# Attention over all pixels: denominators in column tiles, inverses spread by row tiles, x updated in place

**Profile.** The page is one execution under the profiler, slowest core; times in us unless marked ns, Lnnn a source line. Parts: engine busy times, 40 slices in busy tenths (PEclk is TensorE's granted clock), DMA queues, the critical chain, the costliest instruction groups (busy, mean ns, idle before and its releaser), DMA issues. The chain is left out here.

```text
span 5009.9 us, 127251 instructions
## 1 busy us (share of the span) xinstructions
PE 4596.1 (92%) x40360; PEld 3462.1 (69%) x40360; DVE 3458.7 (69%) x6123; ACT 2839.4 (57%) x5148; POOL 2727.3 (54%) x2842
## 2 busy tenths in 40 slices
PE   2799999559966999999999999998899999999999
PEld 2799999448865888888888888887544444444444
DVE  7355455456764777777777777776777777777777
ACT  1112122566653666666666666665467777777777
POOL 4000000129932888888888888887344444444444
PEclk9999999779987999999999999999899999999999
DMA  0557575766624555555555555554845555555555
GB/s 5 166 168 214 155 213 172 317 271 222 224 75 140 172 170 178 165 179 167 175 172 169 178 164 179 169 174 143 268 152 204 215 184 201 200 202 201 195 205 187
DMA packets 740809, 915.30 MB, mean 183 GB/s; under 512 B 45047, under 2 KB 686712, under 8 KB 703608
## 3 DMA queue, kind: packets, MB, share of 16 engines
q1 hardware_dynamic: 740732, 914.33, 54.9%
HBM read 636.05 MB, written 278.13 MB: 182 GB/s over the span
## 5 line engine op out<-in xcount | busy, mean ns | idle before, releaser
L1727 POOL TENSOR_TENSOR qz<-q,inv_den 128x512 f32<-128x512 f32 x512 | 649.5, 1268 | 699.6 <-ACT inv_den L1714 699.6
L1268 PE MATMUL mid_ps<-toeplitz,u 128*128 128x256 f16 x6144 | 758.4, 273 | 0.5 <-issue 0.5
L1280 PE MATMUL y_ps<-toeplitz,mid 128*128 128x256 f16 x6144 | 754.5, 273 | 0.6 <-DVE mid L1361 0.6
L1201 POOL TENSOR_TENSOR v_norm<-v,channel_scalars 128x512 f32<-128x512 f32 x512 | 532.3, 1040 | 388.2 <-DVE v L1354 388.1
L1268 PEld LDWEIGHTS mid_ps<-toeplitz,u 128*128 128x128 f16 x6144 | 580.8, 98 | 115.8 <-issue 51.3
L1280 PEld LDWEIGHTS y_ps<-toeplitz,mid 128*128 128x128 f16 x6144 | 601.1, 98 | 70.4 <-DVE mid L1361 0.8
L1354 DVE SCALAR_TENSOR_TENSOR v<-field_ps,channel_scalars,xin 128x512 f32<-128x512 f32 x512 | 384.4, 751 | 344.4 <-PE field_ps L1254 339.0
L1216 POOL TENSOR_TENSOR u<-v_norm,u 128x512 f16<-128x512 f32 x512 | 592.3, 1157 | 40.1
L1324 ACT ACTIVATE conv_junk<-xout 128x512 f32<-128x512 f32 x512 | 322.6, 630 | 502.5 <-DVE xout L1372 502.5
L1740 DVE TENSOR_SCALAR q_relu<-q_ps,layer_biases 128x512 f32<-128x512 f32 x512 | 384.3, 751 | 306.8 <-ACT q_exp L1704 306.5
L1682 PE MATMUL den_ps<-q,w_den 128*128 128x512 f32 x1024 | 529.5, 599 | 8.9 <-DVE q L1750 8.7
(11 more groups left out here) (260 smaller groups left out, 8479.4 us busy)
## 6 DMA issues: line engine op xcount, KB each, us to landing
quad<-in_x SPq DMA_DIRECT2D x512, 256.0 KB, 3.8
xin<-in_x SPq DMA_DIRECT2D x512, 256.0 KB, 3.8
x<-xout SPq DMA_DIRECT2D x512, 256.0 KB, 3.4
att_in<-x SPq DMA_DIRECT2D x128, 1024.0 KB, 6.8
out<-att_out SPq DMA_DIRECT2D x128, 1024.0 KB, 4.8
w_row<-in_w SPq DMA_DIRECT2D x32, 2048.0 KB, 10.8
toeplitz<-kernel_parts SPq DMA_DIRECT2D x128, 384.0 KB, 3.9
sample_rows<-x SPq DMA_DIRECT2D x32, 1024.0 KB, 5.9
```

Of the source, the lines that this page charges most:

```text
L1201: return nc.gpsimd.tensor_tensor(out[:].rearrange("p t w -> p (t w)"), v[k % 4][:].rearrange("p t w -> p (t w)"), by, ALU.mult)
L1268: last = nc.tensor.matmul(ps_m[k % 2][:, m, :], u[k % 2][:, f, t, P * m:P * (m + 1)], matrix_rows(j, 0, g, t), start=t == 0 and (f, g) == ...
L1280: last = nc.tensor.matmul(ps_y[k % 2][:, m, :], mid[k % 2][:, f, t, P * m:P * (m + 1)], matrix_rows(j, 1, g, t), start=t == 0 and (f, g) = ...
L1727: nc.gpsimd.tensor_tensor(qz[k % 4][:], q[k % 4][:], inv_den[k % 2][:], ALU.mult).then_inc(scaled, 1)
```

**Old kernel.**

| | before |
|---|---|
| time, median of 3 | 5038.81 us |
| profiled execution, its own time | 5011.69 us |
| its span | 5009.9 us |
| TensorE matmul busy | 4596.1 us (92%) |
| VectorE busy | 3458.7 us (69%) |
| ScalarE busy | 2839.4 us (57%) |
| GpSimd busy | 2727.3 us (54%) |
| DMA, mean over the span | 183 GB/s |

**Computes.**

```python
def _gn(v, G=32, eps=1e-5): ...          # group norm over the image
# --- layers 0 to 2: two Fourier layers and a state-space convolution ---
...
# --- layer 3: linear attention over all 65,536 pixels ---
q = jnp.einsum('oc,bchw->bohw', q_w, x) + q_b[None, :, None, None]      # x here is _gn(x)
...                                                                      # k, v from every 4th row and column
Q = _feature_map(_to_seq(q))             # elu(t) + 1 = min(exp(t), 1) + max(t, 0)
KV = jnp.einsum('nshd,nshv->nhdv', K, Vn)
Z = 1.0 / (jnp.einsum('nlhd,nhd->nlh', Q, K.sum(axis=1)) + EPS)          # one per pixel and head
out = jnp.einsum('nlhd,nhdv,nlh->nlhv', Q, KV, Z) * S
...
out = jnp.einsum('oc,bchw->bohw', proj_w, out) + proj_b[None, :, None, None]
return x + out
```

**Change tried.** Four tiles form a group. The denominators of a group are four matmuls with 32 columns of weights each (every fourth column of `w_den`, four per head), into the four quarters of one PSUM bank; one Ln and one Exp invert all four. Four matmuls with 32 rows of weights (`head_row`, one row a head) then copy each inverse to its head's channels, into four PSUM banks. The multiplication goes to VectorE, reading the inverse from PSUM. The relu goes to ScalarE, the min becomes an instruction of its own on VectorE, and the sum of the two goes to GpSimd. The query bank stays double, denominators and outputs have one bank each. x is updated in its buffer, in pieces of 4096 pixels. Queries and feature maps run ten tiles ahead.

```diff
+    head_row = (c[:, None] % K0 == K0 // HEADS_L3 * (c[None, :] // (C // HEADS_L3))) * 1.0
...
-AHEAD = 8
+AHEAD = 16
...
-        T, SETS, PER = 512, 4, 4
+        T, SETS, PER, HELD, Q = 512, 8, 4, 16, 32
+        HALVES = 2
...
-        ps_q, ps_d, ps_o = ([ctx.enter_context(nc.psum_tensor(f"{n}{j}", [P, T], F32)) for j in range(2)]
-                            for n in ("q_ps", "den_ps", "out_ps"))
+        xs = sb("att_x", [P, HALVES * px], SETS // HALVES)
+        e, r, q, qz = sb("q_exp", [P, T], 4), sb("q_relu", [P, T], 4), sb("q", [P, T], HELD), sb("qz", [P, T], 4)
+        log_den, inv_den = sb("log_den", [P, T], 1)[0], sb("inv_den", [P, T], 2)
+        ps_q, ps_d, ps_z, ps_o = banks("q_ps", 2), banks("den_ps", 1)[0], banks("inv_ps", PER), banks("out_ps", 1)[0]
...
+        def by_group(eng, lead, period):
+            def whole(n):
+                return (n // GROUPS_B, n % GROUPS_B // SETS, n % SETS) if 0 <= n < B * GROUPS_B else None
+            for n in range(-lead, 0):
+                period(lambda d: whole(n + d))
+            for b in range(B):
+                with eng.Fori(0, TURNS - 1) as i:
+                    for s in range(SETS):
+                        period(lambda d: (b, i + (s + d) // SETS, (s + d) % SETS))
+                for s in range(SETS):
+                    period(lambda d: whole((b * TURNS + TURNS - 1) * SETS + s + d))
...
         @block.sync
...
+                if at(0) and at(0)[2] % HALVES == HALVES - 1:
+                    b, i, s = at(0)
+                    j = s // HALVES
+                    sp.wait_ge(out_kept, done(tile(at(0), PER - 1)))
+                    sp.dma_start(part(out, b, i, j), xs[j][:]).then_inc(stored[j], 16)
+                if at(5) and at(5)[2] % HALVES == 0:
+                    b, i, s = at(5)
+                    j = s // HALVES
+                    sp.wait_ge(stored[j], (i + b * TURNS) * 16 + 16)
+                    sp.dma_start(xs[j][:], part(x3, b, i, j)).then_inc(x_in[j], 16)
...
         @block.tensor
-                side_by_side(pe, TURNS, NT, [(6, queries), (4, denominators), (0, outputs)])
...
+            def queries(g, k):
+                b, i, s = g
+                n = tile(g, k)
+                if k == 0 and s % HALVES == 0:
+                    pe.wait_ge(x_in[s // HALVES], (i + b * TURNS) * 16 + 16)
+                pe.wait_ge(relued, reusable(n, 2))
+                nc.tensor.matmul(ps_q[k % 2][:], w_q[:, b, :], x_of(g, k), start=True, stop=True)\
+                    .then_inc(q_made, 1)
+            def denominators(g):
+                pe.wait_ge(q_kept, done(tile(g, PER - 1)))
+                pe.wait_ge(logged, reusable(group(g), 1))
+                for k in range(PER):
+                    last = nc.tensor.matmul(ps_d[Q * k:Q * (k + 1), :], w_den[:, g[0], ::PER], q[PER * (g[2] % 4) + k][:],
+                                            start=True, stop=True)
+                last.then_inc(den_made, 1)
+            def spread_heads(g):
+                pe.wait_ge(inverted, done(group(g)))
+                pe.wait_ge(scaled, reusable(tile(g, PER - 1), PER))
+                pe.sem_inc(begun, 1)
+                for k in range(PER):
+                    s = slice(Q * k, Q * (k + 1))
+                    last = nc.tensor.matmul(ps_z[k][:], head_row[s, :], inv_den[g[2] % 2][s, :], start=True, stop=True)
+                last.then_inc(spread_made, 1)
+            def outputs(g, k):
+                n = tile(g, k)
+                pe.wait_ge(scaled, done(n))
+                pe.wait_ge(out_kept, reusable(n, 1))
+                nc.tensor.matmul(ps_o[:], w_out[:, g[0], :], qz[k][:], start=True, stop=True).then_inc(out_made, 1)
+            def period(at):
+                if at(0):
+                    spread_heads(at(0))
+                if at(1):
+                    denominators(at(1))
+                for j in range(PER):
+                    ahead = at((10 + j) // PER)
+                    if ahead:
+                        queries(ahead, (10 + j) % PER)
+                    if at(0):
+                        outputs(at(0), j)
+            by_group(pe, 3, period)
...
         @block.scalar
-                side_by_side(sc, TURNS, NT, [(6, exponential), (4, invert)])
+            def maps(g, k):
+                n, bias = tile(g, k), biases[:, 0, g[0]:g[0] + 1]
+                sc.wait_ge(q_made, done(n))
+                sc.wait_ge(q_kept, reusable(n, 4))
+                nc.scalar.activation(e[k][:], ps_q[k % 2][:], ACT.Exp, bias=bias).then_inc(exped, 1)
+                nc.scalar.activation(r[k][:], ps_q[k % 2][:], ACT.Relu, bias=bias).then_inc(relued, 1)
+            def invert(g):
+                n = group(g)
+                sc.wait_ge(den_made, done(n))
+                nc.scalar.activation(log_den[:], ps_d[:], ACT.Ln, bias=eps[:]).then_inc(logged, 1)
+                sc.wait_ge(logged, done(n))
+                sc.wait_ge(spread_made, reusable(n, 2))
+                nc.scalar.activation(inv_den[g[2] % 2][:], log_den[:], ACT.Exp, scale=-1.0).then_inc(inverted, 1)
+            def period(at):
+                if at(1):
+                    invert(at(1))
+                for j in range(PER):
+                    ahead = at((10 + j) // PER)
+                    if ahead:
+                        maps(ahead, (10 + j) % PER)
+            by_group(sc, 3, period)
...
         @block.gpsimd
-                    nc.gpsimd.tensor_tensor(qz[k % 4][:], q[k % 4][:], inv_den[k % 2][:], ALU.mult).then_inc(scaled, 1)
-                side_by_side(po, TURNS, NT, [(2, scale)])
+            def add_maps(g, k):
+                n = tile(g, k)
+                po.wait_ge(clipped, done(n))
+                po.wait_ge(relued, done(n))
+                po.wait_ge(scaled, reusable(n, HELD))
+                nc.gpsimd.tensor_tensor(q[PER * (g[2] % 4) + k][:], e[k][:], r[k][:], ALU.add).then_inc(q_kept, 1)
+            def period(at):
+                for j in range(PER):
+                    ahead = at((10 + j) // PER)
+                    if ahead:
+                        add_maps(ahead, (10 + j) % PER)
+            by_group(po, 3, period)
...
         @block.vector
-                side_by_side(ve, TURNS, NT, [(6, relu), (5, finish_map), (0, add_up)])
+            def clip(g, k):
+                ve.wait_ge(exped, done(tile(g, k)))
+                nc.vector.tensor_scalar(e[k][:], e[k][:], 1.0, None, ALU.min).then_inc(clipped, 1)
+            def scale(g, k):
+                n = tile(g, k)
+                ve.wait_ge(spread_made, done(group(g)))
+                ve.wait_ge(out_made, reusable(n, 4))
+                nc.vector.tensor_tensor(qz[k][:], q[PER * (g[2] % 4) + k][:], ps_z[k][:], ALU.mult).then_inc(scaled, 1)
+            def add_up(g, k):
+                b, x = g[0], x_of(g, k)
+                ve.wait_ge(out_made, done(tile(g, k)))
+                nc.vector.scalar_tensor_tensor(out=x, in0=ps_o[:], scalar=biases[:, 1, b:b + 1], in1=x,
+                                               op0=ALU.add, op1=ALU.add).then_inc(out_kept, 1)
+            def period(at):
+                if at(0):
+                    add_up(at(0), PER - 1)
+                for j in range(PER):
+                    now, ahead = at(1), at(1 + (10 + j) // PER)
+                    if now:
+                        scale(now, j)
+                        if j:
+                            add_up(now, j - 1)
+                    if ahead:
+                        clip(ahead, (10 + j) % PER)
+            by_group(ve, 4, period)
```

More of the change, by code:

```diff
@@ L78, in constants @@
         "dft_x": dft_x, "dft_y": dft_y, "same_group": same_group,
-        "same_head": same_head, "ident": np.eye(P), "ones": np.ones((P, P)), "fine": rows(powers),
+        "same_head": same_head, "head_row": head_row, "ident": np.eye(P), "ones": np.ones((P, P)), "fine": rows(powers),
         "coarse": rows(STEP * powers), "hermitian": rows(hermitian),
@@ L1611, in _, with attend @@
             side_by_side(ve, B, NT, [(2, add_bias), (1, relu), (0, make_keys)])
-def attend(nc, sem, x3, out, w_q, w_den, w_out, biases):
+def attend(nc, sem, a, x3, out, w_q, w_den, w_out, biases):
     with ExitStack() as ctx:
@@ L1633, in attend, with banks @@
-        block = ctx.enter_context(nc.Block())
-        px = PER * T
-        def tile(b, i, k):
-            return b * (TURNS * NT) + i * NT + k
+        def banks(name, n):
+            return [ctx.enter_context(nc.psum_tensor(f"{name}{j}", [P, T], F32)) for j in range(n)]
+        _, where = constants()
+        T, SETS, PER, HELD, Q = 512, 8, 4, 16, 32
+        HALVES = 2
+        GROUPS_B = NPIX // (T * PER)
+        TURNS = GROUPS_B // SETS
+        px = PER * T
+        xs = sb("att_x", [P, HALVES * px], SETS // HALVES)
@@ new lines, in attend @@
+        e, r, q, qz = sb("q_exp", [P, T], 4), sb("q_relu", [P, T], 4), sb("q", [P, T], HELD), sb("qz", [P, T], 4)
+        log_den, inv_den = sb("log_den", [P, T], 1)[0], sb("inv_den", [P, T], 2)
```

(50 more changed lines are left out.)

**Estimate beforehand.** TensorE bounded the attention stage before; with the change, waits of outputs and clips make 4.5 + 3.2 + 2.1 + 2.6, about 12.4 us a group, 2.1 more, times 128 is 265 us: 5,300 us, range 5,130 to 5,420.

**After the run.** Run time went up by 3.0%.

The changed kernel takes 5189.88 us (median of 4, 5176.47 to 5203.80) where the kernel before takes 5039.57: ratio 1.0301, 95% interval 1.0267 to 1.0335. It is slower by 150 us.

A forecast was written before the change was run, and what follows sets the result against it.

The forecast's parts named there:

- TensorE work removed: Attention stage: two full matmuls a tile stay, denominators and spreads share tiled passes; 9.3 us of TensorE a group, 1.0 less.
- The single output bank: Outputs wait for add_up: 2.1 us from output to output; three gaps and the group's turn give 10.5 us, no gain.
- The clip behind its Exp: VectorE's clip waits for the Exp of a query matmul issued behind the previous output: 4.8 us for two slots, 2.4 each.
- The size: Sum for a group of four tiles in the attention stage: 4.5 + 3.2 + 2.1 + 2.6, about 12.4 us.
- The base: From group to kernel: 2.1 us a group more than the 10.3 before, times 128 groups, is 265 us.
- The way to the other side: TensorE and ScalarE slip ahead so clips never wait, bank costs less: 9.5 us a group, about 4,940 us; faster 0.12.
- The rival explanation: Stated with the experiments: time goes in the group's turn, where TensorE switches tilings; edits leave groups above 11.2 us; no chance given.

**Why the prediction was right in direction and too high in size.**

The main cause of the 150 us is a ring of in-order waits together with the single output bank, not the tiled matmuls. The ring: an output matmul waits for the add_up of the tile before it; add_up stands, in VectorE's order, behind a scale and a clip; the clip waits for the Exp of a query matmul; and TensorE issues that query only behind an earlier output. A group of four tiles took 10.3 us undisturbed before and 11.67 after. Four kernels show the cause:

| | undisturbed group | stage / 128 | ratio to the kernel before |
|---|---|---|---|
| the change as made | 11.67 us | 11.83 us | 1.0301 |
| with it, VectorE clips one tile later | 10.11 us | 10.29 us | 0.9953 |
| with it, a second PSUM bank for the outputs | 10.30 us | 10.36 us | 0.9957 |
| with both | 9.16 us | 9.31 us | 0.9705 (4877 us), TensorE busy all the time |

The kernel before has 10.3 and 10.56. Either edit alone takes 1.4 to 1.6 us off a group, both 2.5.

- **TensorE work removed, "9.3 us of TensorE a group, 1.0 less".** Right: with both edits TensorE is busy throughout and a group takes 9.16 us, 1.1 less than 10.3. Each set of four tiled matmuls takes 1.07 or 1.03 us to the start of the next matmul; I had allowed 1.2.
- **The single output bank, "2.1 us from output to output", three such gaps and a turn giving 10.5 us, "already no gain".** (The turn goes from a group's last output to the next group's first.) The mechanism is right, but the sum does not add up: its terms, 0.16 + 0.74 + 0.25 + 0.86, make 2.01, and three gaps of 2.1 with the turn of 4.1 make 10.4, not 10.5. With 2.01 it comes to 10.15. Measured, with the clip moved: outputs 2.04 us apart, the group 10.11, so the bank alone takes most of the gain, but a small one was left (0.5%, 35 us of the stage). That 2.01 comes so close is in part luck: from the end of add_up to the matmul it took 0.15 us and not 0.25, but a matmul that had waited took 1.10 to its end and not the 1.02 in the sum.
- **The clip behind its Exp, "A second chain is longer", "4.8 us for two slots".** Right: the second and third gap together took 2.03 + 2.59 = 4.62 us. But as I told it the chain reached the output only through add_up. The kernel with a second output bank shows another way: the output also waits for the scale of its tile, and that stands behind the clip. Hence a second bank alone did not free TensorE; before that run I had expected that it would.
- **The size: "4.5 + 3.2 + 2.1 + 2.6, about 12.4 us".** This is the step that missed. Measured: 4.09 + 2.96 + 2.03 + 2.59 = 11.67. The turn carries over half of the 0.7 us: I put it at 4.1 in one sum and, for no row, at 4.5 in the next; the first was right. The first gap, 3.2 (2.4, and 0.8 for the Ln and Exp of the denominators ahead of the first Exp), is 0.24 too large: put behind the first Exp, these two give back only 0.2 us, as they mostly run while ScalarE would wait for the query matmul anyway.
- **The base: "2.1 more than before, times 128 is 265 us".** 10.3 is the undisturbed period; over the whole stage a group took 1351.4 / 128 = 10.56 before and 1514.7 / 128 = 11.83 after. The difference is 1.28 us a group, 163 us, against the 265 predicted (2.1 times 128 is 269); the median moved 150, as the four executions before were all of the kind that is 27 us longer ahead of this stage, and only two of the four after.
- **The way to the other side, "9.5 us a group, about 4,940 us" if the clips never wait and the bank costs less.** That is what the two edits together make: 9.16 us, 4877 us. The change as made meets neither condition.

The rival explanation, TensorE's change between full, row-tiled and column-tiled matmuls, costs little. Where full matmuls follow each other every 0.86 us, the four steps of the turn take 0.95, 1.07, 1.03 and 0.96 us in the kernel with both edits (the last three are the same in the changed kernel, 4509.27 to 4512.33 in its timeline): from the last output to the spread, from there to the denominators, to the first query and to the first output. That is 0.6 us a group above 0.86 each, and the turn hardly differs between versions: 4.09 in the changed kernel and with the clip moved, 4.12 with two banks, 4.01 with both. The Trainium skill, "TensorEngine Tiling (Array Packing)", section "Tiling Modes", says that a change of the tiling mode drains the engine and that tiles work in parallel. The trace agrees with the second: eight records in 1.09 to 1.14 us where eight in turn would take an estimated 3.4 (8 times 0.43, half of 0.86). The gaps above 0.86 fit the first, but no run here separates a drain from other causes.

**What to carry to other kernels.**

When work is taken off the bounding engine, write out the new ring of waits between the engines before believing the new sum: an instruction that is not urgent (the clip, needed only some tiles later) delays what stands behind it in its engine's order if it is put in the slot in which its input is made. Put it one slot later. A PSUM bank taken from double to single gives the engine a floor of matmul, eviction and restart (2.03 us here, 1.10 + 0.75 + 0.15 and the rest hand-over, against 1.72 for the two matmuls of a tile). Such a floor and such a ring can each hide the gain, so that undoing one shows only a part: 10.11 or 10.30 us a group here, where undoing both gives 9.16.

**What the runs showed of the hardware.**

Four f32 matmuls of 512 columns in four row tiles or four column tiles ran side by side, both f32 records of each included: 1.14 and 1.09 us from start to end, where one full matmul takes 1.02, and 1.07 and 1.03 us to the start of what follows.

The clip on VectorE (512 f32 elements, SBUF to SBUF) takes 0.43 us, and 0.71 where GpSimd is at work when it starts. In the timeline of the changed kernel, GpSimd's addition runs from 4502.55 to 4503.81, the clip issued at 4503.39 ends at 4504.10, 0.29 after it; the next one meets no GpSimd instruction:

```profile
4502.55 1.26 POOL L1787 TENSOR_TENSOR q<-q_exp,q_relu 128x512 f32<-128x512 f32 x1 [3.75 <-ACT q_relu L1757]
...
4503.39 0.71 DVE L1803 TENSOR_SCALAR q_exp<-q_exp 128x512 f32<-128x512 f32 x1
...
4506.41 0.43 DVE L1803 TENSOR_SCALAR q_exp<-q_exp 128x512 f32<-128x512 f32 x1 [0.91 <-ACT q_exp L1756]
```

The Trainium skill, "SBUF — State Buffer", section "Who interferes with whom", says that a VectorE instruction of this kind, `tensor_scalar`, can run in a two-port mode, and that in it VectorE and GpSimd exclude each other, the later one waiting until the earlier ends. The rows agree: issued 0.42 us ahead of the addition's end, the clip ended 0.29 us behind it, where alone it takes 0.43. In the changed kernel it is off the path: the add_up behind that clip and its scale still met its output just as it ended (4504.72, add_up at 4504.75).
